# Copying one or two of sixteen edge gathers a block out of a turned node table in SBUF

**Trace summary.** How to read it: one execution, slowest core, us unless ns; L and a number is a source line. 1 busy time by engine, 2 the same in 40 slices (tenths; PEclk the granted TensorE clock), 3 DMA queues, 4 the chain that set the end, 5 groups by cost and what they waited for, 6 DMA issues and landing times. The chain is left out here.

```text
span 16753.7 us, 144683 instructions
## 1 busy us (share of the span) xinstructions
PE 6564.9 (39%) x36852; PEld 5710.0 (34%) x36852; DVE 6802.5 (41%) x7639; ACT 2370.5 (14%) x4095; POOL 12358.2 (74%) x13058
## 2 busy tenths in 40 slices
PE   4666666665333333333311111111113333343434
PEld 4566556664222222222211111111113333333333
DVE  5555555554333333333321111111125666666665
ACT  1111111111111111111100000000002222222222
POOL 6777777776677777777777777777777777777775
PEclk7766677666666666666655555555556666666666
DMA  3333333332344444444322222222225555555552
GB/s 98 97 97 97 97 97 97 97 97 64 83 106 106 106 106 106 106 106 106 87 58 66 66 66 66 66 66 66 66 56 135 145 145 145 145 145 145 145 145 84
DMA packets 2538218, 1664.67 MB, mean 99 GB/s; under 512 B 1744493, under 2 KB 2045976, under 8 KB 2538054
## 3 DMA queue, kind: packets, MB, share of 16 engines
q1 hardware_dynamic: 1666054, 616.14, 15.0%
q0 software_dynamic: 417408, 431.46, 14.6%
q10 hardware_dynamic: 454720, 616.68, 10.3%
HBM read 919.51 MB, written 743.50 MB: 99 GB/s over the span
## 5 line engine op out<-in xcount | busy, mean ns | idle before, releaser
L307 POOL DMA_INDIRECT e_g<-table,e_idx x9408 | 8876.2, 943 | 2937.1 <-issue 2840.7
L307 POOL DMA_INDIRECT e_g<-table,e_sd x3136 | 2962.5, 945 | 1037.7 <-issue 939.3
L825 PE MATMUL e_zT<-ident,e_g 128*128 128x128 f32 x3136 | 900.2, 384 | 2541.3 <-DMA e_g<-table,e_idx 2541.3
L328 DVE TENSOR_TENSOR_SCAN e_R<-e_same,e_R,e_gT 128x512 f32<-128x512 bf16 x392 | 501.8, 1280 | 3420.7 <-PE e_gT L738 3400.2
L535 DVE TENSOR_TENSOR e_hot_low<-e_numbers,e_low 128x1024 bf16<-128x1024 f32 x784 | 956.6, 1220 | 1749.3 <-PE e_cnt L441 1731.5
L738 PE MATMUL e_gT<-ident,e_g 128*128 128x128 f32 x1568 | 385.9, 428 | 3220.8 <-DMA e_g<-table,e_idx 3220.8
L825 PEld LDWEIGHTS e_zT<-ident,e_g 128*128 128x128 f32 x3136 | 735.4, 289 | 2578.5 <-DMA e_g<-table,e_idx 2347.5
L684 DVE TENSOR_TENSOR_SCAN e_R<-e_reset,e_R,e_zW 128x512 f32<-128x512 bf16 x392 | 501.7, 1280 | 2650.3 <-PE e_zW L641 2623.1
L738 PEld LDWEIGHTS e_gT<-ident,e_g 128*128 128x128 f32 x1568 | 307.5, 224 | 3292.1 <-DMA e_g<-table,e_idx 3292.1
L460 PE MATMUL e_zT<-e_eaT,e_wpad 80*128 80x128 f32 x6272 | 1411.1, 369 | 0.0
L959 ACT COPY e_o<-e_oT 128x512 f32<-128x512 f32 x784 | 458.6, 586 | 6684.2 <-PE e_oT L950 6681.7
(11 more groups left out here) (233 smaller groups left out, 10482.2 us busy)
## 6 DMA issues: line engine op xcount, KB each, us to landing
stream<-e_o ACTq DMA_DIRECT2D x1176, 256.0 KB, 3.7
e_same<-same_d SPq DMA_DIRECT2D x1568, 128.0 KB, 3.2
stream<-e_o ACTq DMA_DIRECT2D x392, 512.0 KB
e_g<-table,e_idx POOLq DMA_INDIRECT x9408, 2.5
own_at_start<-e_zero SPq DMA_DIRECT2D x196, 512.0 KB
e_own<-own_at_start SPq DMA_DIRECT2D x784, 128.0 KB
e_eh<-in_edge_attr SPq DMA_DIRECT2D x784, 128.0 KB
maxes<-e_max ACTq DMA_DIRECT2D x196, 512.0 KB
```

The costliest lines, as they stand in the source:

```text
L307: nc.gpsimd.indirect_dma_start(g[:, j * P + half * F:j * P + (half + 1) * F], None, table, IND(ap=idx[:, half * T + j:half * T + j + 1], a ...
L825: nc.tensor.matmul(in_order(zT[q])[:, jj, :], g[par][:, j * P:(j + 1) * P], ident[:], start=True, stop=False)
```

**Starting point.**

| What | Before |
|---|---|
| median of 3 runs | 16755.54 us (16753.73 to 16764.03) |
| profiled execution, and its span | 16755.38 us, 16753.7 us |
| busy GpSimd (POOL) / VectorE (DVE) / TensorE (PE) / ScalarE (ACT) | 12358.2 / 6802.5 / 6564.9 / 2370.5 us |
| granted TensorE clock, share of full speed | 0.638 |
| 200 us (ten blocks) in edge stage 0: POOL / DVE / ACT / PE busy | 151.05 / 107.61 / 26.87 / 125.37 us, clock 0.70 |
| the same in edge stage 1 | 151.03 / 62.99 / 22.29 / 79.76 us, clock 0.65 |
| the same in edge stage 2 | 151.24 / 25.60 / 11.72 / 36.84 us, clock 0.53 |
| the same in edge stage 3 | 151.24 / 123.43 / 53.30 / 79.50 us, clock 0.67 |

**Task.**

```python
edge_index = jnp.stack([src, dst])
h = jnp.maximum(_layernorm(x, axis=-1), 0.0)      # the same before each layer
# layer 0
msg = jax.nn.relu(x[src] + edge_attr @ W_edge + b_edge)        # edge_attr: E x 10
aggr = jax.ops.segment_sum(msg, dst, num_segments=N_NODES)     # then an MLP and a batch norm
# layer 1
edge_features = jnp.concatenate([x_i, x_j - x_i], axis=-1)     # x_i = x[dst], x_j = x[src]
h = jax.nn.relu(edge_features @ W1 + b1)
out = jax.ops.segment_max(h @ W2 + b2, dst, num_segments=x.shape[0])
# layer 2
rst = jax.ops.segment_sum(h[src], dst, num_segments=N)         # h: linear layer, scaled by degrees
# layer 3
m = jax.nn.relu(feats[src] + edge_h) + EPS                     # edge_h: E x 64
gmax = jax.ops.segment_max(logits, dst, num_segments=N)        # logits = m
ex = jnp.exp(logits - gmax[dst])
a = ex / jax.ops.segment_sum(ex, dst, num_segments=N)[dst]
h = jax.ops.segment_sum(m * a, dst, num_segments=N)            # then a norm and an MLP
```

**Change tried.** Setup turns the first node table with TensorE, and ScalarE draws it into a tile `columns`, which holds every node's 64 features down a column (50,000 bytes on each of 64 partitions); the node stages do the same with the tables of layers 1 to 3. The scratch of GpSimd's DMA descriptors goes from 64 KiB to 8 KiB. Setup also stores, for every edge, four times its source plus 8320 as a 16-bit number: the byte address of the node's column. In each block the last 128 edges of one half, or of both (`COPIED`, by layer and parity of the block), are no longer gathered: ScalarE (`BY_ACT` of them) and VectorE (the others) load their addresses into registers, 32 at a time, and copy one column each, 64 partitions x 4 bytes, into `picked`. TensorE adds `picked` to PSUM by a product with the identity. The copies of a block stand one or two blocks ahead of its other work on ScalarE, and one ahead on VectorE. TensorE's products that don't need gathered rows, in layers 0 and 3, now stand ahead of the wait for them. The edge stages of layers 2 and 3 change in the same way as those shown.

```diff
 Q = T // 4
 HALF = BK // Q
+TAIL = P
+FIRST = 8320
+COPIED = {0: (1, 1), 1: (1, 2), 2: (2, 2), 3: (1, 1)}
+BY_ACT = {0: (96, 96), 1: (88, 160), 2: (136, 136), 3: (96, 96)}
...
 
+        columns = sb("columns", [F, N])
...
+                        nc.vector.tensor_scalar(w_place[:], w_src[:], 4.0, float(FIRST), ALU.mult, ALU.add).then_inc(s_place, 1)
...
+                        for c in range(NC):
+                            act.wait_ge(s_turned, c + 1)
+                            for a in range(2):
+                                nc.scalar.copy(column_view(c, a), turned_view(pT[c % 2], a)).then_inc(s_drawn, 1)
+                        for c in range(NC):
+                            pe.wait_ge(s_dve, SD[f"h{((c + 1) * CH - 1) * PARTS // NT}"])
+                            wait_reuse(pe, s_drawn, 2 * (c - 1))
+                            turn_nodes(pT[c % 2], HN[:, c * CH:(c + 1) * CH, :]).then_inc(s_turned, 1)
...
 
-        def gather(g, table, idx, s):
+        def gather(g, table, idx, s, copied):
             for j in range(T):
                 for half in range(2):
-                    nc.gpsimd.indirect_dma_start(
-                        g[:, j * P + half * F:j * P + (half + 1) * F], None, table,
-                        IND(ap=idx[:, half * T + j:half * T + j + 1], axis=0)).then_inc(s, 16)
-
-        GOT = 2 * T * 16
+                    if j < T - 1 or half >= copied:
+                        nc.gpsimd.indirect_dma_start(
+                            g[:, j * P + half * F:j * P + (half + 1) * F], None, table,
+                            IND(ap=idx[:, half * T + j:half * T + j + 1], axis=0)).then_inc(s, 16)
+
...
+        def pick(engine, copy, picked, names, lo, hi):
+
+            to = picked[:].bitcast(U8)
+            for k in range(lo, hi, 32):
+                _, places = nc.values_load_multi_w_load_instructions(
+                    names[0:1, k:min(k + 32, hi)], engines=(engine,), min_val=FIRST, max_val=FIRST + 4 * (N - 1),
+                    skip_runtime_bounds_check_because="they are four times the number of a node, plus FIRST")
+                for i, place in enumerate(places):
+                    half, e = divmod(k + i, TAIL)
+                    last = copy(to[half * F:(half + 1) * F, 4 * e:4 * e + 4], column_bytes[:, bass.ds(place - FIRST, 4)])
+            return last
+
+        def pick_act(picked, names, layer, par):
+
+            return pick(mybir.EngineType.Activation, nc.scalar.copy, picked, names, 0, BY_ACT[layer][par])
+
+        def pick_dve(picked, names, layer, par):
+
+            return pick(mybir.EngineType.DVE, same_values, picked, names, BY_ACT[layer][par], COPIED[layer][par] * TAIL)
+
+        def tail_order(t):
+
+            return t[:, 0:HALF - TAIL].rearrange("f (p j) -> f j p", j=3)
+
+        def ahead(eng, first, early, late, n=NIT):
+
+            def one(it):
+                first(it + 1, 0)
+                early(it, 1)
+                late(it, 0)
+                first(it + 1, 1)
+                early(it + 1, 0)
+                late(it, 1)
+            first(0, 0)
+            first(0, 1)
+            early(0, 0)
+            one(0)
+            with eng.Fori(1, n - 1) as it:
+                one(it)
+            early(n - 1, 1)
+            late(n - 1, 0)
+            late(n - 1, 1)
+
+        def turn_tail(out, g, picked, copied, start):
+
+            if copied == 1:
+                nc.tensor.matmul(out, g[:, (T - 1) * P:T * P], ident[:], start=start, stop=False, skip_group_check=True)
+            return nc.tensor.matmul(out, ident[:], picked[:], start=start and copied == 2, stop=True, skip_group_check=True)
+
+        def column_view(c, a):
+
+            t = columns.rearrange("f (p c i a) -> f a c i p", c=NC, i=NPR, a=2)
+            return t[:, a, bass.ds(c, 1), :, :]
+
+        def turned_view(p, a):
+
+            return p[a * F:(a + 1) * F, 0:NPR, 0:NP].unsqueeze(1)
 
         def store_rows(act, buf, to, b, s, cols):
...
-                            wait_reuse(sp, gathered[par], it * GOT)
+                            wait_reuse(sp, picked_act[par], it)
+                            wait_reuse(sp, picked_dve[par], it)
+                            sp.sem_inc(loading, 1)
+                            load_names(sp, names[par], rows, names_in[par], COP[par])
+                            wait_reuse(sp, gathered[par], it * GOT[par])
                             wait_reuse(sp, high_made[par], it)
                             sp.sem_inc(loading, 1)
-                            load_rows(sp, sd[par][:, 0:2 * T], src, rows, idx_in[par], 1)
+                            load_tailed(sp, sd[par], src, rows, idx_in[par], 0)
...
                             pe.wait_ge(ea_copied[par], it + 1)
-                            pe.wait_ge(gathered[par], GOT * (it + 1))
+                            wait_reuse(pe, msg_ready[0][1 - par], it + par)
                             for q in range(Q):
-                                if q < Q - 1:
-                                    wait_reuse(pe, msg_ready[q][1 - par], it + par)
                                 for jj in range(4):
-                                    j = 4 * q + jj
-                                    nc.tensor.matmul(in_order(zT[q])[:, jj, :], g[par][:, j * P:(j + 1) * P], ident[:],
-                                                     start=True, stop=False)
                                     for half in range(2):
-                                        mm = nc.tensor.matmul(in_order(zT[q])[:, jj, :], wpad[:, half * T + j, :],
-                                                              eaT[par][:, half * P:(half + 1) * P],
-                                                              start=False, stop=(half == 1))
-                                mm.then_inc(z_ready[q][par], 1)
+                                        nc.tensor.matmul(in_order(zT[q])[:, jj, :], wpad[:, half * T + 4 * q + jj, :],
+                                                         eaT[par][:, half * P:(half + 1) * P],
+                                                         start=(jj == 0 and half == 0), stop=False, skip_group_check=True)
+                            pe.wait_ge(gathered[par], GOT[par] * (it + 1))
+                            for j in range(4):
+                                mm = nc.tensor.matmul(in_order(zT[0])[:, j, :], g[par][:, j * P:(j + 1) * P], ident[:],
+                                                      start=False, stop=True, skip_group_check=True)
+                            mm.then_inc(z_ready[0][par], 1)
+                            for jj in range(3):
+                                nc.tensor.matmul(tail_order(zT[1])[:, jj, :], g[par][:, (4 + jj) * P:(5 + jj) * P], ident[:],
+                                                 start=False, stop=True, skip_group_check=True)
+                            pe.wait_ge(picked_act[par], it + 1)
+                            pe.wait_ge(picked_dve[par], it + 1)
+                            turn_tail(zT[1][:, HALF - TAIL:HALF], g[par], picked[par], COP[par], False
+                                      ).then_inc(z_ready[1][par], 1)
 
                         def turn_out(it, par):
                         act.wait_ge(s_w, 16 * (2 * T + 2))
+
+                        def copies(it, par):
+                            act.wait_ge(names_in[par], 16 * COP[par] * (it + 1))
+                            wait_reuse(act, z_ready[Q - 1][par], it)
+                            act.sem_inc(act_picks, 1)
+                            pick_act(picked[par], names[par], 0, par).then_inc(picked_act[par], 1)
...
-                        staggered(act, relu, give)
+                        ahead(act, copies, relu, give)
...
+                        def copies(it, par):
+                            dve.wait_ge(names_in[par], 16 * COP[par] * (it + 1))
+                            wait_reuse(dve, z_ready[Q - 1][par], it)
+                            dve.sem_inc(dve_picks, 1)
+                            pick_dve(picked[par], names[par], 0, par).then_inc(picked_dve[par], 1)
...
-                        staggered(dve, histogram, scan)
+                        def early(it, par):
+                            histogram(it, par)
+                            copies(it, par)
+                        staggered(dve, early, scan)
...
+                                mm = nc.tensor.transpose(in_order(gT[0])[:, j, :], g[par][:, j * P:(j + 1) * P], ident[:])
+                            mm.then_inc(g_turned[0][par], 1)
+                            wait_reuse(pe, z_made[1][1 - par], it + par)
+                            for jj in range(3):
+                                nc.tensor.transpose(tail_order(gT[1])[:, jj, :], g[par][:, (4 + jj) * P:(5 + jj) * P], ident[:])
+                            pe.wait_ge(picked_act[par], it + 1)
+                            pe.wait_ge(picked_dve[par], it + 1)
+                            turn_tail(gT[1][:, HALF - TAIL:HALF], g[par], picked[par], COP[par], True
```

(157 more changed lines are left out.)

185 lines of the change are left out of this document (158 added, 27 removed).

**After the run.** Run time went up by 102.6%.

The changed kernel takes 33940.62 us (median of 4 runs, 33940.21 to 33945.54) against 16754.64 us: the ratio is 2.0256, 95% interval 2.0221 to 2.0291. It is twice as slow.

A forecast was written before the change was run, and what follows sets the result against it. The prediction took GpSimd's gather issues to bound all four stages. 16,755 less 1,345 for fewer gathers, plus 50 for turned tables and 130 for edge 0's lost saving, gave about 15,600 us, range 15,400 to 16,300.

The forecast's parts named there:

- GpSimd's gathers set the pace before: All four edge stages: GpSimd's gather issues, about 1.26 us each, set the 20 us block; 1,078 fewer save about 1,345 us.
- A copy costs 0.07 us: Small copies replacing gathers, 128 or 256 a block: an estimated 0.07 us each, 7 to 11 us a block on ScalarE.
- the case in which the kernel ends slower: Register-addressed copies with address loads cost about 0.11 us: the kernel takes about 17,500 us; chance of slower 0.13.
- the 50 us that the prediction gave the tables: Outside the blocks: ten turned table chunks in setup and at three node stages add an estimated 50 us.
- In the middle stages the copies fit under the gathers: Edge 1: about 9 us of copies added to a serial chain of some 8 us stay under 18.1 us of gathers.
- Edge stage 0 is tight: Edge 0: ScalarE's 96 copies, then TensorE's products, make about 20 us against 18.7 us of gathers; about half of 245 us lost.

**Why the prediction was wrong.**

**The main cause.** The changed kernel takes 33,940 us against 16,755 us because the address of every copied edge has to be loaded into a register of ScalarE or VectorE, at 0.21 to 0.22 us a register. ScalarE's 2,940 loads have a median of 6.74 us, that of 32 registers; in a block of edge stage 2 ScalarE ran nothing for 5.6 us of it. With the same copies at fixed addresses, and so without the loads, the kernel took 17,414 us: 16,527 of the 17,186 us of loss are gone. With the loads alone and one copy in 32 left it still took 27,856 us, and with half as many registers loaded 24,730 us.

**GpSimd's gathers set the pace before, at about 1.25 us each; 1,078 fewer save 1,345 us.** The reading of the kernel before was right, and the gathers that are left cost the same (943 ns busy, starts 1.25 us apart). The saving didn't reach the end, because the gathers stopped being the bound: ScalarE's chain became longer than a block's gathers in all four stages, 36 to 44 us against 17.5 to 18.7 us.

**A copy costs 0.07 us: the step that failed.** The prediction took this from two short VectorE instructions that began 0.07 us apart, and from two ScalarE copies that took 1.07 us together and 0.59 us alone. Those rows price an instruction whose address is in the program. They hold no row of a register load, and the prediction had no term for it; it only put "with its address loads" into the case in which the kernel ends slower, at 0.11 us a copy. Measured on ScalarE: 8.74 us for 32 copies with their loads, so 0.273 us a copy. The copy alone was under-priced too, 0.098 us there: the two ScalarE copies show an overlap of about 0.1 us (2 x 0.59 - 1.07), and not what a small copy costs. For VectorE 0.07 us was about right (3,699 us for 49,392 copies at fixed addresses, 0.075 us each). The shape of the sum was right. Take the block times that the prediction gave for 0.11 us (24.6, 21.5, 17.8 and 20.2 us) and add 0.163 us (0.273 less 0.11) for each of ScalarE's 96, 124, 136 and 96 copies: 40.2, 41.7, 40.0 and 35.8 us, against 43.0, 44.2, 42.8 and 36.4 us measured. With the 1,075 us outside the blocks of before (16,755 less 4 x 196 x 20 us) and the 50 us that the prediction gave the tables, that is about 32,000 us. Part of the 1,900 us left is the start of a block: in a block of stage 2 ScalarE idled 9.12 us ahead of the first 32 copies and 5.6 us ahead of the next ones. The rest was not followed.

**In the middle stages the copies fit under the gathers.** This failed as well. The prediction put 9 us of copies on a chain of some 8 us in edge stage 1, against 18.1 us of gathers. By busy time VectorE and ScalarE still seem to have room, 31% and 33% of the new span, but register loads aren't counted as busy: they show as ScalarE's "issue" idle of 18,651 us ahead of the copies, and stage 1 took 44.2 us a block. At fixed addresses it still took 21.0 us, more than the 20 us of before: 12.0 us of copies and some 9 us of the rest of ScalarE's chain.

**Edge stage 0 is tight.** The chain was right, its sum too short: the copies stand ahead of the copy of the turned attributes, and TensorE's products behind that. The prediction summed 20 us a block, 6.7 us of it the 96 copies. At fixed addresses the copies took 9.2 us and the block 23.8 us, against 20 us before. So with no register loaded at all, the change was still 3.9% slower (interval 3.7 to 4.1%) in this order of work.

**What was not the cause.** GpSimd waited most for its indices, 12,069 us by the profile. With the indices loaded ahead of the wait for the copies the kernel took 33,960 us, the same, and GpSimd's idle time ahead of these gathers stayed (16,236 against 16,229 us): the chain of the block set the pace, whatever released GpSimd last. The smaller scratch for descriptors doesn't show in a gather's time or spacing; it wasn't run by itself.

**What to carry to other kernels.**

When data decides an address, price the way of the address to the engine, and not only the instruction that uses it: here 0.21 us a register against 0.1 us for the copy, so 128 edges cost 35 us of ScalarE's time (128 x 0.273, by its own price) to spare one gather of 1.25 us. Busy shares don't show such loads: look for "issue" idle ahead of a group and ask for the line that loads. Before moving work to idle engines, also write down the chain that each engine's order makes: here a job put ahead of a link was added to the chain, however idle the engine was.

**What the runs showed of the hardware.**

- The load of registers from an SBUF tile took time in proportion to their number: 1.71 us for 8, 3.39 us for 16 (with half as many registers loaded) and 6.74 us for 32 on ScalarE, with 16-bit values, and 7.12 us for 32 on VectorE. Only about 1 us of it overlapped the copies ahead of it. The Trainium skill, page "Runtime: NRT & Kernel Launch", section "Instruction fetch mechanics", gives about 200 ns a register for a `TENSOR_LOAD`, even in bulk, and speaks there of loads that the runtime puts in; the trace agrees with the figure, at 0.21 us on ScalarE, for a kernel's own loads out of SBUF.
- Copies of 64 partitions x 4 bytes on ScalarE took 3.14 us for 32 with their addresses in registers, and 9.23 us for 96 with fixed ones. Less the 0.19 us of the last copy, one begins 0.095 us after the other in both: the register address itself added nothing that these rows show.
